# Transposes of the block maxima: in two 64-row halves behind the first score unit, evacuated between the first and the second exponential

**Profiler page.** The page is one execution under the profiler, slowest core; times in us unless marked ns, Lnnn a source line. Parts: engine busy times, 40 slices in busy tenths (PEclk is TensorE's granted clock), DMA queues, the critical chain, the costliest instruction groups (busy, mean ns, idle before and its releaser), DMA issues.

```text
span 1077.0 us, 19054 instructions
## 1 busy us (share of the span) xinstructions
PE 979.7 (91%) x6680; PEld 546.5 (51%) x6680; DVE 831.6 (77%) x1514; ACT 832.0 (77%) x1593; POOL 360.8 (33%) x478
## 2 busy tenths in 40 slices
PE   1279999999999999999999999999988479999998
PEld 1144454444544444454444544544432368888886
DVE  6387888888888888888888888898880647776865
ACT  2437889889888888889889888888854058988985
POOL 7543444345444445444445344441150000000000
PEclk9657999999999999999999999999975669999999
DMA  3582535255362534635355362564300003314310
GB/s 88 101 150 45 116 70 111 59 105 100 67 120 58 116 70 84 118 70 109 62 102 100 68 118 58 116 159 78 117 2 2 2 2 78 79 21 69 63 37 10
DMA packets 32712, 83.48 MB, mean 78 GB/s; under 512 B 10945, under 2 KB 17737, under 8 KB 26217
## 3 DMA queue, kind: packets, MB, share of 16 engines
q1 hardware_dynamic: 31488, 81.30, 37.6%
q10 hardware_dynamic: 1128, 0.97, 0.3%
HBM read 15.98 MB, written 1.11 MB: 16 GB/s over the span
## 4 chain that ended last, share of the span: by engine, by line
PE 69%; ACT 18%; DVE 5%; issue 3%; SPq 2%; DMA 2%; ACTq 0%; POOLq 0%; POOL 0%; DVEq 0%
PE PV L721 19%; PE B L688 16%; ACT probs L567 13%; PE A L655 9%; PE A L808 3%; PE A L809 3%; PE A L810 3%; PE B L808 3%; PE B L809 3%; PE B L699 3%; PE B L810 3%; ACT parts L512 2%; PE B L627 1%; PE B L745 1%; PE PV L793 1%
## 5 line engine op out<-in xcount | busy, mean ns | idle before, releaser
L567 ACT ACTIVATE probs<-B 128x512 f32<-128x512 f32 x1024 | 533.4, 599 | 84.8 <-PE B L688 84.2
L940 DVE TENSOR_REDUCE mx<-A 128x1 f32<-128x1024 f32 x256 | 313.4, 1224 | 116.7 <-PE A L655 115.0
L688 PE MATMUL B<-stageQ,stageK 50*128 50x512 f32 (+2 forms) x1280 | 376.0, 403 | 0.9 <-DMA stageQ<-nmT 0.3
L655 PE MATMUL A<-stageK,stageQ 48*128 48x512 f32 (+2 forms) x1536 | 316.9, 384 | 25.1 <-DMA stageQ<-parts 20.4
L688 PEld LDWEIGHTS B<-stageQ,stageK 50*128 50x128 f32 x1280 | 193.5, 196 | 179.3 <-ACT probs L567 107.0
L721 PE MATMUL PV<-probs,vh 128*32 128x512 f32 x2048 | 282.1, 624 | 0.0
L947 DVE TENSOR_REDUCE mx<-A 128x1 f32<-128x896 f32 x256 | 276.5, 1080 | 0.0
L655 PEld LDWEIGHTS A<-stageK,stageQ 48*128 48x128 f32 x1536 | 193.5, 194 | 48.7 <-issue 22.7
L699 PE MATMUL B<-ident,dm 64*128 64x64 f32 x512 | 123.3, 241 | 15.1 <-ACT nmT L552 9.7
L430 POOL CAST nmp<-nm 128x4 fp32r<-128x4 f32 x64 | 13.9, 217 | 347.2 <-DVE nm L959 347.2
L699 PEld LDWEIGHTS B<-ident,dm 64*128 64x128 f32 x512 | 71.4, 139 | 63.9 <-ACT nmT L552 36.7
(11 more groups left out here) (141 smaller groups left out, 1024.1 us busy)
## 6 DMA issues: line engine op xcount, KB each, us to landing
stageK<-parts SPq DMA_DIRECT2D x64, 320.0 KB, 5.5
stageQ<-parts SPq DMA_DIRECT2D x64, 256.0 KB, 3.4
stageK<-parts SPq DMA_DIRECT2D x64, 160.0 KB, 5.7
stageQ<-parts SPq DMA_DIRECT2D x64, 128.0 KB, 3.6
stageQ<-parts SPq DMA_DIRECT2D x64, 64.0 KB, 3.2
stageQ<-nmT SPq DMA_DIRECT2D x256, 4.0 KB
parts<-in_w SPq DMA_DIRECT2D x2, 2048.0 KB, 9.2
gates_a<-scratch SPq DMA_DIRECT2D x2, 1536.0 KB, 14.4
```

Source lines behind the costliest of these rows:

```text
L567: act.activation(probs[:, (BT * t + c) % PROBS, :], B[e % BRING][:, :], ACT.Exp)\
L655: return pe.matmul(out_, query_rows(k, i, v, DOT, P * r, P), key_rows(k, j, v, DOT, c0, cn), start=True, stop=True, skip_group_check=True)
L688: return pe.matmul(out_, key_rows(k, j, v, SHIFTED, P * r, P), query_rows(k, i, v, SHIFTED, c0, cn), start=True, stop=True, skip_group_che ...
L940: dve.tensor_reduce(mx[:, n % 2, r, 0:1], A[0][:, :], AX.X, ALU.max).then_inc(a_free, 1)
```

**Old kernel.**

| what | value |
| --- | --- |
| time, median of 3 runs (lowest to highest) | 1079.29 us (1076.48 to 1080.8) |
| profiled execution: its own time, its span | 1078.84 us, 1077.0 us |
| mean granted TensorE clock, share of full | 0.937 |
| busy TensorE, VectorE, ScalarE, GpSimd | 979.7, 831.6, 832.0, 360.8 us |
| exponentials of the score units | 1024 of 599 ns, 533.4 us |
| accumulations into PV | 2048 records, 282.1 us |
| chain that ended last: PE, ACT, DVE | 69%, 18%, 5% |

**Computes.**

```python
attn_scores = einsum('bhqd,bhkd->bhqk', q, k) / sqrt(8)
time_diffs = abs(t[:, None] - t[None, :])
decay_mask = einsum('hnqk,hn->hqk', dp[:, :, None, None] ** time_diffs, mix)   # 16 heads, 2 decays
attn_probs = softmax(attn_scores * decay_mask, axis=-1)
out = einsum('bhqk,bhkd->bhqd', attn_probs, v)
x = x + out_projection(out)
# then layer norm, router, 8 experts 128 -> 512 -> 128, gates, residual
```

**Modification.** The 128-row transpose of the block maxima becomes two transposes of 64 rows each, into the columns of the same bank. The first half is issued behind unit 0, the second behind `a_first`, ahead of unit 1, and waits for the first. The ring place of the maxima moves from ahead of unit 0 to between units 0 and 1; so in those steps unit 2 takes the bank that unit 0 had. ScalarE's copy to `nmT` moves to between the first and the second exponential. Waits elsewhere are renumbered by `unit(t, c)` and count the same events as before.

```diff
     for t in range(FIRST_STEP, LAST_STEP):
         begin[t] = n
-        n += sum(f(t) is not None for f in (nm_at, base_at, sum_at))
+        n += sum(f(t) is not None for f in (base_at, sum_at))
         scores[t] = n
         n += BT if 0 <= t < STEPS else 0
+
+        n += nm_at(t) is not None
...
 def ring_of_nm(n):
-    return RING[BT * n - 3]
+    t = BT * n - 3
+    return SCORES[t] + (1 if 0 <= t < STEPS else 0)
+
+
+def unit(t, c):
+
+    return SCORES[t] + c + (1 if c >= 1 and nm_at(t) is not None else 0)
...
+            def maxima_out(n):
+                e = ring_of_nm(n)
+                if n >= 1:
+                    k, i = divmod(n - 1, NB)
+                    act.wait_ge(shifted[i], 16 * LV * (k + 1))
+                act.wait_ge(b_made, e + 1)
+                act.activation(nmT[:], B[e % BRING][0:2 * BT, 0:P], ACT.Copy).then_inc(b_used, 1)
+
             for t in range(FIRST_STEP, LAST_STEP):
...
-                if nm_at(t) is not None:
-                    e = ring_of_nm(nm_at(t))
-                    if nm_at(t) >= 1:
-                        n, i = divmod(nm_at(t) - 1, NB)
-                        act.wait_ge(shifted[i], 16 * LV * (n + 1))
-                    act.wait_ge(b_made, e + 1)
-                    act.activation(nmT[:], B[e % BRING][0:2 * BT, 0:P], ACT.Copy).then_inc(b_used, 1)
...
                 for c in range(BT):
+                    if c == 1 and nm_at(t) is not None:
+                        maxima_out(nm_at(t))
                     if 0 <= t < STEPS:
-                        e = SCORES[t] + c
+                        e = unit(t, c)
...
+            def maxima_rows(n, h):
+
+                rows = slice(HALF * h, HALF * (h + 1))
+                return pe.transpose(B[ring_of_nm(n) % BRING][0:2 * BT, rows],
+                                    nmp[rows, n % 2].rearrange("p a t -> p (a t)"), ident[rows, rows])
+
...
-                if nm_at(t) is not None:
-                    n = nm_at(t)
-                    e = ring_of_nm(n)
-                    pe.wait_ge(nm_split, 3 * n + 2)
-                    if e >= BRING:
-                        pe.wait_ge(b_used, e - BRING + 1)
-                    pe.transpose(B[e % BRING][0:2 * BT, 0:P], nmp[:, n % 2].rearrange("p a t -> p (a t)"), ident[:])\
-                        .then_inc(b_made, 1)
...
-                    b_product(b_bank(SCORES[t])[:, :], k, i, r, first, 0, 0, QB).then_inc(b_made, 1)
+                    b_product(b_bank(unit(t, 0))[:, :], k, i, r, first, 0, 0, QB).then_inc(b_made, 1)
+                n = nm_at(t)
+                if n is not None:
+                    pe.wait_ge(nm_split, 3 * n + 2)
+                    if ring_of_nm(n) >= BRING:
+                        pe.wait_ge(b_used, ring_of_nm(n) - BRING + 1)
+                    maxima_rows(n, 0).then_inc(nm_half, 1)
                 if ahead:
                     a_first(t + LEAD)
+                if n is not None:
+
+                    pe.wait_ge(nm_half, n + 1)
+                    maxima_rows(n, 1).then_inc(b_made, 1)
                 if scores:
-                    b_product(b_bank(SCORES[t] + 1)[:, :], k, i, r, i ^ 1, 1, 0, QB).then_inc(b_made, 1)
+                    b_product(b_bank(unit(t, 1))[:, :], k, i, r, i ^ 1, 1, 0, QB).then_inc(b_made, 1)
                     if r == 0:
                         pe.wait_ge(nm_split, 3 * (t // BT) + 3)
-                    b_bank(SCORES[t] + 2)
+                    b_bank(unit(t, 2))
                     turned(t, r, 1 - half_of(i)).then_inc(half_made, 1)
...
-                    b_product(b_bank(SCORES[t] + 3)[:, :], k, i, r, second, 0, 0, QB).then_inc(b_made, 1)
+                    b_product(b_bank(unit(t, 3))[:, :], k, i, r, second, 0, 0, QB).then_inc(b_made, 1)
```

More of the change, by code:

```diff
@@ L99, in ring_of_nm @@
 def ring_of_nm(n):
-    return RING[BT * n - 3]
+    t = BT * n - 3
+    return SCORES[t] + (1 if 0 <= t < STEPS else 0)
+def unit(t, c):
+    return SCORES[t] + c + (1 if c >= 1 and nm_at(t) is not None else 0)
 def ring_of_base(k):
     t = T * k - 36
-    return k if k < EARLY_BASES else RING[t] + (nm_at(t) is not None)
+    return k if k < EARLY_BASES else RING[t]
 def ring_of_sum(k):
     t = T * k + 18
-    return RING[t] + (nm_at(t) is not None) + (base_at(t) is not None)
+    return RING[t] + (base_at(t) is not None)
 def build_program(nc, a, out):
@@ L222, in build_program @@
         b_made, b_used = sem("b_made"), sem("b_used")
-        half_made = sem("half_made")
+        half_made, nm_half = sem("half_made"), sem("nm_half")
         pv_used, pv_out = sem("pv_used"), sem("pv_out")
@@ L340, in _ @@
                         if k >= 2:
-                            sp.wait_ge(b_made, SCORES[T * (k - 2) + BT * b + BT - 1] + BT)
+                            sp.wait_ge(b_made, unit(T * (k - 2) + BT * b + BT - 1, 3) + 1)
                         queries(k, b)
@@ L344, in _ @@
                         if k >= 2:
-                            sp.wait_ge(b_made, SCORES[T * (k - 1) - 1] + BT)
+                            sp.wait_ge(b_made, unit(T * (k - 1) - 1, 3) + 1)
                         keys(k, at - 4)
@@ L698, in turned @@
                 rows = slice(HALF * h, HALF * (h + 1))
-                return pe.transpose(B[(SCORES[t] + 2) % BRING][:, P * r + HALF * h:P * r + HALF * (h + 1)],
+                return pe.transpose(B[unit(t, 2) % BRING][:, P * r + HALF * h:P * r + HALF * (h + 1)],
                                     dm[rows, (t // BT) % 3, r, :], ident[rows, rows])
+            def maxima_rows(n, h):
+                rows = slice(HALF * h, HALF * (h + 1))
+                return pe.transpose(B[ring_of_nm(n) % BRING][0:2 * BT, rows],
+                                    nmp[rows, n % 2].rearrange("p a t -> p (a t)"), ident[rows, rows])
             def around(t, k, i, r):
-                bank = B[(SCORES[t] + 2) % BRING]
+                bank = B[unit(t, 2) % BRING]
                 c0 = 256 * (1 - r // 2)
@@ L717, in accumulate @@
                     pe.wait_ge(pv_out, t // BT)
-                pe.wait_ge(b_used, SCORES[t] + BT)
+                pe.wait_ge(b_used, unit(t, 3) + 1)
                 tiles = key_tiles(i, r)
@@ L950, in maxima_second @@
                 if m >= 3 * BT:
-                    dve.wait_ge(b_made, SCORES[m - 3 * BT] + BT)
+                    dve.wait_ge(b_made, unit(m - 3 * BT, 3) + 1)
                 dve.tensor_tensor_reduce(dm[:, n % 3, r, :], A[1][:, 896:1024], masks[:, k % 2, :], 1.0, -3.0e38,
@@ L967, in _ @@
             dve.wait_ge(w1_in, 16)
-            dve.wait_ge(b_made, SCORES[STEPS - T - 1] + BT)
+            dve.wait_ge(b_made, unit(STEPS - T - 1, 3) + 1)
             dve.tensor_copy(w1h[:], w1).then_inc(w1_high, 1)
```

**Effect.** Slower: a run takes 1.7% more time than it did.

The changed kernel takes 1098.73 us (median of 4 runs, 1097.59 to 1100.18) against 1080.05 us before in the same comparison: 18.7 us more, ratio 1.0166 with a 95% interval of 1.0113 to 1.0219. Lines of the changed kernel are numbered a little higher: L699 is the score product (L688 before), L710 the transposed diagonal block (L699), L578 the exponential (L567), L738 PV (L721), L716 the new half transposes, L553 the copy to `nmT`, L561 the copy to `pvs`.

What follows compares the result with a forecast made beforehand. A latency loop through three banks bounds each step; in steps with maxima, 1.27 us of wait, 0.85 to PV and 1.00 of PV give about 3.12 us, 17 to 19 us more over 64 steps: 1097 us, between 1084 and 1108.

Steps and rivals of the forecast that it cites:

- The loop that bounds a step: Step without maxima: unit 0, its exponential, unit 3 in that bank, PV, next unit 0; a latency loop of 2.67 us.
- The gain: Step with maxima: the transpose ahead of unit 0 leaves the path, 0.19 us each, at most 12 us over 64 steps.
- The new wait: Unit 2 takes unit 0's bank and waits for its exponential, delayed by the pvs copy, until 1.27 us into the step.
- The work behind the wait: From the first transposed diagonal block to PV: 0.85 us, against 0.93 us before, which included some of unit 3's wait.
- the way in which it would have been faster: Block to unit 3 in about 0.1 us, array halves side by side: about 1071 us; chance of faster 0.08.
- The sum: Step with maxima about 3.12 us, 0.26 to 0.30 us more than before; over 64 steps 17 to 19 us more.
- The rivals: Experiments' alternatives to the ring shift: halves cost the time (undone: 1080 to 1087 us), or the copy's place (about 1098 us).

**Why the prediction was right.**

**The main cause.** The kernel was slower by 18.7 us (1098.73 against 1080.05 us) because the ring of three PSUM banks shifted. The four score units of a step of the attention loop (units 0 to 3, each 128 keys by 512 queries) take these banks in turn; with the place of the transposed row maxima between units 0 and 1, unit 2 takes unit 0's bank and waits for ScalarE's exponential of unit 0. The transposed diagonal block, which opens unit 2, started 1.28 us into the step instead of 0.93, and everything behind it in TensorE's order with it, up to the accumulation of the values into PV, which ends the step. The step with the maxima, one in four, grew from 2.86 to 3.11 us. Counted from unit 0, the block came 0.55 us later (1.28 against 0.73); 0.20 us of transpose ahead of unit 0 came off that, and 0.10 us between the block and PV, where unit 3 no longer waits for the exponential. With that wait alone added to the kernel before, it took 1109.32 us, 28 us more.

**The loop that bounds a step** without maxima was forecast as unit 0, its exponential, unit 3 in the same bank, PV, unit 0 of the next step: 2.67 us. Those steps kept a median of 2.66 to 2.67 us in every kernel, so nothing that a longer step lost came back in the next.

**The gain** of taking the transpose from ahead of unit 0 was put at 0.19 us a step, 12 us at most. It did go off the path: unit 0 now opens the step.

**The new wait** of unit 2 was forecast to end 1.27 us into the step, since the copy of PV to `pvs` holds ScalarE until 0.73 us; with the 0.60 us of an exponential these terms give 1.33 and not 1.27. It ended at 1.22. The exponential starts 0.11 us before the record of the copy to `pvs` ends (518.98 against 519.09), so the copy holds it up by only 0.04 us beyond the 0.59 us that lie between unit 0 and its exponential in a step without maxima. "ScalarE: Activation LUTs" of the Trainium skill (What ACT_TABLE_LOAD costs) gives about 93 ns of overlap for back-to-back activations; the trace agrees, with 0.11 us. The block then started 0.06 us behind the exponential's end, a hand-over that the forecast put at nothing. That the block's start came out at 1.28 us is thus in part luck: two errors of 0.05 to 0.06 us cancel.

**The work behind the wait**, from the diagonal block to PV, was put at 0.85 us, from 0.93 before with a share of unit 3's wait in it. It measured 0.83 us, and 0.83 or 0.84 in three further kernels where nothing else held unit 3. This is what decided the sign: the way in which it would have been faster needed about 0.1 us from the block to unit 3, and unit 3 starts 0.46 us behind it (520.09 against 519.63). The copy to `nmT` ended at 519.71, ahead of unit 3, as forecast.

**The sum** was 3.12 us a step, 0.26 to 0.30 us more than before (its terms give 0.26; no row stands behind the 0.30), and 17 to 19 us in all, 1097 us; measured were 3.11 us and 18.7 us. The total is closer than the steps account for, and that is luck. Of the 19.3 us between the two profiled executions 16.1 lie in the 63 steps with the maxima between the first PV and the last, 0.26 us each in the mean: half of them grew by 0.23 to 0.24 us (median), the others by 0.28 to 0.31. The other steps come to 0.0 us together; 1.9 us lie ahead of the first PV and 1.4 behind the last, and their cause was not followed. The forecast also had no term for the later copy to `nmT`: in step 224 of this execution unit 0 waited 1.7 us for the DMA that places the copied rows, against 0.3 us before, the granted clock was 0.5 (1.2 GHz) for 3.4 us from that step on, and this step and the next took 2.9 us more.

**The rivals.** With one undivided transpose in place of the halves the kernel still took 1097.14 us and the step 3.10 us, so the halves are not the cause. With the copy to `nmT` kept between the exponentials, but the transpose, undivided and behind unit 1, in PV's bank and no ring place, the step fell to 2.90 us and the time to 1086.93 us, so the copy's place is not the main cause. The 5.6 us above the kernel before that stay there are not settled; in its profiled execution most of the growth lies in three steps with a wait for the DMA of `nmT` and a low clock. The transpose's place behind unit 0 is not free in every arrangement: with one undivided transpose behind unit 0, but ring place and copy put back as before, the step was 3.02 us in the median and the time 1085.49 us, since the late transpose then delays the copy and the exponential behind it. In the changed kernel the exponential stands ahead of the copy, so this cost is not part of its loss.

**What to carry to other kernels.**

In a ring of buffers, a short-lived tile is not free where it is put: it moves every later tile to another buffer, and so to another evacuation. Before moving one, write down for each later tile which evacuation it now waits for, and count what stands behind that wait in the engine's order up to the end of the loop; here the block started 0.55 us later behind unit 0, and only 0.30 us came off elsewhere, 0.20 of them the transpose that was to be saved. The steps behind took as long as before and gave nothing back, so the 0.26 us in the mean of 63 steps stand in the time as 16.1 us.

**What the runs showed of the hardware.**

A 128-row transpose behind a product of 512 columns on 50 rows started 0.42 to 0.43 us after it (511.01 behind 510.59, 516.09 behind 515.66), while a 64-row transpose on the other half of the rows started 0.01 us after it (518.36 behind 518.35).

In 93 of the 256 steps of the changed kernel unit 3, a product of 512 columns, is recorded 0.11 to 0.31 us ahead of the last product of unit 2, one of 128 columns, which stands before it in the program and works on the other half of the rows (520.09 against 520.25 in the step shown).

Times of one kernel moved with the mean granted clock: ten runs of the kernel with the undivided transpose behind unit 0, and ring place and copy as before, went from 1080.42 us at 0.946 to 1090.01 us at 0.935. In its profiled run the granted clock was 1.00 from 140 to 800 us and 0.65 from 800 to 860 us, so much of what varies may lie outside the attention loop that the change touches; this was not tested. The loop is not always spared: in the profiled runs of the changed kernel and of the kernel without a ring place the granted clock was 0.5 for 3.4 us and 10.2 us inside it, behind a wait of TensorE of 1.7 and 2.3 us for a DMA.
